# A graph network's second layer: one of five compares reads its names from PSUM instead of SBUF

### What does this kernel compute?

```python
h = jnp.maximum(_layernorm(x, axis=-1), 0.0)
# _L1_gnn_ref(h, edge_attr_4, ...):
ss, vv = (s[src], v[src])                   # a row of 160 floats for every edge
...                                         # products with the edge's four factors, linear maps
m_agg = jax.ops.segment_sum(m, dst, num_segments=n)
h = jnp.concatenate([hs, hv.reshape(n, 3 * MUL1)], axis=1)
return x + jax.nn.relu(h)
```

### What does the change do?

Before the fifth compare of a turn VectorE copies the names of that tile from `arena` (SBUF) to `wanted`, a 128x128 piece of the PSUM tile `mixed`, waits for its own copy on a new semaphore, and compares from there. The diff also lets turns leave out one of the five fetched tiles, but with `SPARSE = None` no turn does: `picked` returns all five, and `weight` is 1 everywhere. `q` names the turn of the period to which a tile belongs; it differs from `p` only for tiles of the next turn.

```diff
+SPARSE, SPARED = None, 1
...
-        wanted_of = [early_named[:, i, :] for i in range(EARLY)] + [late_named]
+        wanted_of = [early_named[:, i, :] for i in range(EARLY)] + [wanted]
...
+            late_copied = sem(L + "late_copied")
...
+            def picked(p):
+                return [i for i in range(NP) if not (p == SPARSE and i == SPARED)]
+
+            def turn_after(p, it):
+                return (p + 1) % PERIOD if p >= 0 else 0 if it == LEAD - 1 else -1
...
+            def weight(p, i):
+                return 2 if p == SPARSE and i == SPARED + 1 else 1
...
-                        others |= {j for v, j in PICKS if v == u}
+                        others |= {PICKS[i][1] for i in picked(p) if PICKS[i][0] == u}
...
-                def compare(f, i, nxt, s):
+                def compare(f, i, nxt, q, s):
...
                     wide = [P, NT, P]
+                    if i >= EARLY:
+                        nc.vector.tensor_copy(wanted, late_named).then_inc(late_copied, 1)
+                        dve.wait_ge(late_copied, f + (nxt + 1))
                     nc.vector.tensor_tensor(match[MATCH_OF[i]][:], wanted_of[i].unsqueeze(1).to_broadcast(wide),
                                             node_id_sb[:].unsqueeze(2).to_broadcast(wide),
-                                            ALU.is_equal).then_inc(match_done, 1)
+                                            ALU.is_equal).then_inc(match_done, weight(q, i))
...
-                    nc.vector.tensor_reduce(g[:, slot(p, u, j), :], banks[:, BANK_OF[i], 0:2 * D].rearrange("p (h c) -> p c h", h=2),
-                                            AXX, ALU.add).then_inc(found_copied, 1)
+                    nc.vector.tensor_reduce(g[:, slot(q, u, j), :], banks[:, BANK_OF[i], 0:2 * D].rearrange("p (h c) -> p c h", h=2),
+                                            AXX, ALU.add).then_inc(found_copied, weight(q, i))
```

More of the change, by code:

```diff
@@ L654, in edge_layer, with picks_at @@
             pass_of = {}
-            def picks_at(o, s, ahead):
+            def picks_at(o, s, p, it, ahead):
                 u, nxt = (o + ahead) % UNROLL, (o + ahead) // UNROLL
@@ L660, in picks_at @@
                     return []
-                return [(i, nxt) for i in range(NP) if PICKS[i][0] == u]
+                q = turn_after(p, it) if nxt else p
+                return [(i, nxt, q) for i in picked(q) if PICKS[i][0] == u]
+            def picked(p):
+                return [i for i in range(NP) if not (p == SPARSE and i == SPARED)]
+            def turn_after(p, it):
+                return (p + 1) % PERIOD if p >= 0 else 0 if it == LEAD - 1 else -1
             def exists(i, s):
                 return s is None or s < GROUPS and PICKS[i][1] < tiles_of(s)
+            def weight(p, i):
+                return 2 if p == SPARSE and i == SPARED + 1 else 1
             def fetched(s):
@@ L989, in compare @@
                         dve.sem_inc(match_done, 1)
+                        dve.sem_inc(late_copied, 1)
                         return
@@ L995, in compare, with join @@
                     wide = [P, NT, P]
+                    if i >= EARLY:
+                        nc.vector.tensor_copy(wanted, late_named).then_inc(late_copied, 1)
+                        dve.wait_ge(late_copied, f + (nxt + 1))
                     nc.vector.tensor_tensor(match[MATCH_OF[i]][:], wanted_of[i].unsqueeze(1).to_broadcast(wide),
                                             node_id_sb[:].unsqueeze(2).to_broadcast(wide),
-                                            ALU.is_equal).then_inc(match_done, 1)
-                def join(f, p, i, nxt, s):
+                                            ALU.is_equal).then_inc(match_done, weight(q, i))
+                def join(f, i, nxt, q, s):
                     if not exists(i, s):
@@ L1085, in stage @@
                             for u in range(2):
-                                for i, nxt in picks_at(0, s, u):
-                                    compare(f, i, nxt, s + u)
+                                for i, nxt, q in picks_at(0, s, p, it, u):
+                                    compare(f, i, nxt, q, s + u)
                     live = s is None or s < GROUPS
@@ L1095, in stage @@
                         if s == 0:
[L1096 to L1101, removed]
+                            for i, nxt, q in picks_at(o, s, p, it, 0):
+                                join(f, i, nxt, q, s)
+                        for i, nxt, q in picks_at(o, s, p, it, 2) if live else []:
+                            compare(f, i, nxt, q, None if s is None else s + 2)
+                        for i, nxt, q in picks_at(o, s, p, it, 1) if live else []:
+                            join(f, i, nxt, q, None if s is None else s + 1)
                     if live:
@@ L1177, in aggregate @@
                             pe.wait_ge(row_landed[p], 16 * P * e + 16 * P)
-                        if not own_weights and (o % UNROLL, j) in PICKS:
-                            pe.wait_ge(found_copied, NP * f + (PICKS.index((o % UNROLL, j)) + 1))
+                        if not own_weights:
+                            for i in picked(p):
+                                if PICKS[i] == (o % UNROLL, j):
+                                    pe.wait_ge(found_copied, NP * f + (i + 1))
                         if own_weights and j in (a for a, b in CHUNKS):
@@ L1205, in find0, with find @@
                     last.then_inc(found, 1)
-                def find(f, i, nxt, s):
+                def find(f, i, nxt, q, s):
                     if not exists(i, s):
@@ L1216, in find @@
                                                 start=(t == 0), stop=(t == NT - 1))
-                    last.then_inc(found, 1)
+                    last.then_inc(found, weight(q, i))
                 def lin2(f, end):
@@ L1234, in stage @@
                             pe.wait_ge(split_ready, 1)
[L1235 to L1238, removed]
+                            for i, nxt, q in picks_at(o, s, p, it, 0):
+                                find(f, i, nxt, q, s)
+                        for i, nxt, q in picks_at(o, s, p, it, 1) if s is None or s < GROUPS else []:
+                            find(f, i, nxt, q, None if s is None else s + 1)
                     elif o == 1:
```

### What did one profiled run look like?

The page is one execution under the profiler, slowest core; times in us unless marked ns, Lnnn a source line. Parts: engine busy times, 40 slices in busy tenths (PEclk is TensorE's granted clock), DMA queues, the critical chain, the costliest instruction groups (busy, mean ns, idle before and its releaser), DMA issues.

```text
span 1930.6 us, 57886 instructions
## 1 busy us (share of the span) xinstructions
PE 1743.2 (90%) x16272; PEld 1517.5 (79%) x16272; DVE 1610.8 (83%) x2961; ACT 180.1 (9%) x390; POOL 1423.8 (74%) x1439
## 2 busy tenths in 40 slices
PE   8989898989888888899975999999999999999997
PEld 6667676767767676667645999999999989999897
DVE  7888787878787878878888998988888888988886
ACT  5100000010010100000032000000000000000000
POOL 4677777777777777777755777777777777777774
PEclk9899999999999999999976999999999999999998
DMA  8344343444343433333323332323232232322323
GB/s 268 107 104 106 104 106 104 106 105 105 94 115 95 105 104 105 105 104 105 103 65 96 78 75 72 76 66 77 69 75 75 69 79 67 78 71 75 76 69 92
DMA packets 110507, 181.05 MB, mean 94 GB/s; under 512 B 30328, under 2 KB 74992, under 8 KB 110016
## 3 DMA queue, kind: packets, MB, share of 16 engines
q0 software_dynamic: 67440, 115.19, 24.8%
q1 hardware_dynamic: 35592, 59.07, 9.8%
q10 hardware_dynamic: 7112, 2.94, 0.7%
HBM read 170.04 MB, written 7.05 MB: 92 GB/s over the span
## 4 chain that ended last, share of the span: by engine, by line
PE 44%; POOL 21%; issue 12%; ACTq 9%; DVE 8%; DMA 3%; ACT 2%; DVEq 1%; POOLq 0%
POOL g L848 21%; PE sums L1204 10%; ACTq L733 8%; PE sums L1190 8%; PE w_ps L1158 7%; PE w_ps L1215 6%; PE hid_ps L1144 5%; PE sums L1225 4%; DVE match L996 2%; PE sums L1194 2%; DMA g<-node_table 1%; ACTq L730 1%; DMA g<-node_table,src 1%; ACT arena L874 1%; DVE arena L1042 1%
## 5 line engine op out<-in xcount | busy, mean ns | idle before, releaser
L848 POOL DMA_INDIRECT g<-node_table,src x1394 | 1398.1, 1003 | 452.3 <-issue 409.2
L1215 PE MATMUL w_ps<-split,match 128*128 128x320 f32 x3600 | 565.4, 315 | 6.1 <-DVE match L996 6.0
L1215 PEld LDWEIGHTS w_ps<-split,match 128*128 128x128 f32 x3600 | 538.2, 190 | 7.1 <-DVE match L996 7.1
L996 DVE TENSOR_TENSOR match<-hid_ps,node_id_sb 128x3200 fp32r<-128x3200 f32 x116 | 399.0, 3459 | 7.7 <-ACT hid_ps L894 7.5
L1042 DVE TENSOR_TENSOR arena<-w_ps,g 128x384 f32<-128x384 f32 (+3 forms) x693 | 298.2, 458 | 54.7 <-PE w_ps L1158 38.4
L1158 PE MATMUL w_ps<-fc_sb,arena 64*128 64x224 f32 x1612 | 223.6, 384 | 96.0 <-ACT arena L874 54.6
L1194 PE MATMUL sums<-g,sel 128*128 128x160 f32 x1612 | 247.8, 303 | 42.8 <-DMA g<-node_table,src 34.8
L1190 PEld LDWEIGHTS sums<-arena,sel 128*32 128x32 f32 x6448 | 200.3, 112 | 107.1 <-issue 68.6
L1158 PEld LDWEIGHTS w_ps<-fc_sb,arena 64*128 64x128 f32 x1612 | 173.2, 195 | 129.9 <-DVE arena L1036 76.8
L968 DVE TENSOR_TENSOR sel<-mixed,sh 128x896 f32<-128x896 f32 x232 | 251.7, 1085 | 26.9
L1194 PEld LDWEIGHTS sums<-g,sel 128*128 128x128 f32 x1612 | 227.1, 190 | 54.1 <-issue 25.9
(11 more groups left out here) (108 smaller groups left out, 699.4 us busy)
## 6 DMA issues: line engine op xcount, KB each, us to landing
g<-node_table SPq DMA_DIRECT2D x2304, 0.6 KB
g<-node_table ACTq DMA_DIRECT2D x2304, 0.6 KB
arena<-edge_feat_dram SPq DMA_DIRECT2D x60, 512.0 KB
g<-node_table,src POOLq DMA_INDIRECT x1394
named<-src_rows_dram SPq DMA_DIRECT2D x30, 320.0 KB
X<-x_dram SPq DMA_DIRECT2D x5, 400.0 KB, 6.6
named<-src_rows_dram SPq DMA_DIRECT2D x30, 64.0 KB
sh<-edge_sh_dram SPq DMA_DIRECT2D x1, 1624.0 KB
```

The costliest lines, as they stand in the source:

```text
L848: nc.gpsimd.indirect_dma_start(out=g[:, slot(p, u, j), :], out_offset=None, in_=table[layer], in_offset=bass.IndirectOffsetOnAxis(ap=src[: ...
L996: nc.vector.tensor_tensor(match[MATCH_OF[i]][:], wanted_of[i].unsqueeze(1).to_broadcast(wide), node_id_sb[:].unsqueeze(2).to_broadcast(wid ...
L1215: last = nc.tensor.matmul(banks[:, BANK_OF[i], 0:2 * D], match[MATCH_OF[i]][:, t, :], split[:, t, :], start=(t == 0), stop=(t == NT - 1))
```

### What were the times without the change?

| what | value |
|---|---|
| median of 3 runs | 1931.6 us (1929.72 to 1934.15) |
| the profiled execution | 1932.38 us, its span 1930.6 us |
| TensorE (PE) busy | 1743.2 us, 90% |
| VectorE (DVE) busy | 1610.8 us, 83% |
| GpSimd (POOL) busy | 1423.8 us, 74% |
| ScalarE (ACT) busy | 180.1 us, 9% |
| chain that ended last, by engine | PE 44%, POOL 21%, issue 12%, ACTq 9%, DVE 8% |

### What happened to the run time?

Change in run time: -1.1%.

| | kernel before | changed kernel |
|---|---|---|
| median | 1931.96 us (1929.72 to 1934.15, 4 runs) | 1910.55 us (1908.95 to 1913.89, 4 runs) |
| ratio to before | 1 | 0.9891, 95% interval 0.9872 to 0.9911 |
| profiled execution, its span | 1932.38 us, 1930.6 us | 1908.95 us, 1907.1 us |
| GpSimd busy | 1423.8 us | 1349.8 us |

The change saves 21.4 us, not the 39 us of the forecast, and the time lies above the range.

The account below looks back on a forecast made before the run. It took POOL's back-to-back gathers to bound layer two, with PE the bound after the change; 1931.6 us less 42.8 us of PE waiting plus 4 us for late rows and the copy gave 1893 us, range 1881 to 1908.

Parts of the forecast that it names:

- the 39 us of the forecast: Whole kernel: the predicted saving, 42.8 us of waiting taken off and 4 us given back, from 1931.6 to 1893 us.
- the range: Whole kernel: the changed kernel's time was expected between 1881 and 1908 us.
- This cause: Layer two: GpSimd's gather stands still while VectorE compares two SBUF operands, 72 us of standstill over 606 gathers.
- the row that it rested on: Layer two timeline: gather beside the compare from arena, 3.79 us against 0.95 us, said to end when that compare ends.
- nearly 2.8 us: Layer two: the gather's standstill in each of the 27 turns, given for 72 us in all.
- The new bound: Layer two: POOL would need 760 us, below PE's 794, so PE becomes the bound.
- The step that failed: Layer two, before the aggregation: PE's 42.8 us of waiting comes off, less 4 us for late rows and the copy.
- The cap: Layer two: the gain is limited to PE's 46 us of idle time, not 72 us.
- The copy: VectorE, each turn: 128x128 copy with hand-over costs 0.4 us, 11 us in 27 turns, mostly off the path.

Follow-up runs that it names:

- The version without either wait: Changed kernel with the ScalarE queue's rows issued earlier in layer two (16 instead of 12 in two turns, none instead of 8 in the last): 1879.0 us, ratio 0.9742.
- the one without it: Kernel before with node numbers in PSUM for the fifth compare, no copy in the turns, and rows issued earlier: 1880.5 us, ratio 0.9750.

### Why the direction was right and the gain only half of what was forecast

**What the change did.** In layer two GpSimd issued gathers back to back and set the pace. Once a turn VectorE's fifth compare read both operands from SBUF, and the gather beside it took 3.1 to 4.3 us instead of 0.95 us. With one operand in PSUM no gather of the changed kernel is longer than 0.99 us, and GpSimd's busy time fell by 74 us. This cause was forecast, with 72 us for its size, and it is shown from four sides: with the copy made but the compare left on SBUF the gathers' mean went back to 1069 ns and the time to 1933.2 us; with the other operand, the node numbers, in PSUM instead of the names it was 1908.5 us, as in the changed kernel (1910.6 us); with two compares a turn from SBUF there were two long gathers a turn and 2001.1 us; and the diff's other edits have no part in it, since the kernel with the node numbers in PSUM does not have them and ends at the same time. The Trainium skill, page "SBUF — State Buffer", section "Who interferes with whom", has the rule: VectorE with two SBUF inputs contends with a GpSimd instruction that reads SBUF. This trace agrees, with 3.79 us beside 0.95 us. The same section infers that such a compare should leave the making of DMA descriptors alone; here the instruction that was held was the indirect DMA's own, so on that point the measurement decides.

**A detail that was wrong.** The forecast let the long gather end with the compare. In the row that it rested on the compare ends at 1327.40 us and the gather at 1328.22 us, 0.8 us later: it is held until the compare is over and then still has most of its own 0.95 us to do. All 27 long gathers of the stretch end 0.81 to 0.83 us behind their compare. The forecast's "nearly 2.8 us" a turn does not follow from its 72 us in 27 turns (2.7 us); the 27 gathers took 74.2 us more than 0.95 us each, 2.75 us a turn. The sum did not hang on either.

**The new bound.** It was forecast that not all 72 us would reach the end, because TensorE would become the bound. That was right: GpSimd's waits for TensorE rose from 4.3 to 40.6 us. In the chain of work that ended last, followed back through layer two, GpSimd's gathers held 47.6% before and are not among the twelve largest parts after, while the row transfers of the ScalarE queue grew from 3.5 to 10.4%.

**The step that failed.** The forecast took all 42.8 us of TensorE's waits before the aggregation as recoverable and gave back only 4 us for rows that still come late and for the copy. The mechanism was right, and this term was too small. The waits that stayed are 21.8 us, 19.5 of them for one tile that the ScalarE queue fetches row by row. 21.8 - 4 = 17.8 us is the shortfall, 39 - 21.4 = 17.6 us. The profile before gave that tile 6.1 us of waits, a lower bound, since the gathers' own delay hid the rest. When turns became shorter, the queue's chain did not: in the last turn of each three ScalarE takes TensorE's result, the queue issues 24 rows at 0.45 us, ScalarE does a cast, and the queue issues 8 more rows. Before, that ran from 1323.61 to 1340.23 us, after from 1318.29 to 1334.93 us, 16.6 us both times, and in the shorter turn TensorE is there first. Two pairs of lines of the kernel before show it, the two ends of that chain, and the wait for that tile in the first period, in which no gather was late:

```profile
1323.61 0.38 ACT L880 ACTIVATE lin_sb<-sums 80x256 f32<-80x256 f32 x1 [17.88 <-PE sums L1225]
...
1337.12 3.11 ACTq L733 DMA_DIRECT2D g<-node_table  x8
```
```profile
1156.47 1.79 PE L1194 MATMUL sums<-g,sel 128*128 128x160 f32 x12
1160.80 0.54 PE L1194 MATMUL sums<-g,sel 128*128 128x160 f32 x2 [2.54 <-DMA g<-node_table]
```

With no late gather in front of it TensorE already waited 2.54 us for that tile. Nine periods of that are 23 us, near the 19.5 us that stayed. The term should have come from there or from the chain's length, not from the sum of the waits so far.

**The proof.** With eight of those rows moved to the two turns before, where the queue stood idle for 4.2 us in each, the changed kernel took 1879.0 us. With that tile left to GpSimd it took 1880.3 us. With four rows more in the late turn it took 1936.5 us, more than before the change. The same early rows without the change gave 1930.0 us, a ratio of 1.0000: the two waits lay side by side, and only the longer one counted.

**The cap was too low as well.** The forecast capped the gain at TensorE's 46 us of idle time. The version without either wait gained 50 us and left TensorE idle for 5.6 of 780 us. The rest came out of TensorE's busy time: 141.2 ns for a matmul instead of 143.1, about 10 us in 27 turns. Part of this is the clock. Behind some stalls the granted clock was for a while at the lower of its two levels (0.66 in the 3.4 us behind one of them, 1.00 up to it), and the 50 matmuls of the fetch then took 8.6 to 9.2 us instead of 7.60 us. Between 1080 and 1860 us there were four such groups before the change (5.6 us too much), six after it (8.7 us), none with the rows early. In the kernel before, the clock is not the whole of it: with the rows early but the change left out there was one such group, and a matmul still took 143.0 ns. The mean of a matmul did not move between the kernel before and the changed one (143.1 and 143.0 ns), so on balance it adds nothing to the shortfall.

**The copy.** It was forecast at 0.4 us a turn and mostly off the path. It takes 0.27 us, with its hand-over 0.3 us. Made alone, with the compare left on SBUF, it cost 2.5 to 7.5 us together with the diff's other edits; of two kernels bound by TensorE, the one with it took 1879.0 us and the one without it 1880.5 us.

**Left open.** Why the copy alone costs a part of its length while GpSimd sets the pace was not tried further. Nor does any run show why the clock fell behind six of eight like stalls and not behind the other two, or what the rest of the longer matmuls of the kernel before is.

### What carries over to other kernels?

Where GpSimd issues gathers, look for a single long one beside a VectorE instruction with both operands in SBUF; moving either operand to PSUM frees it, and the small one (here 25 columns, copied once) will do. Before summing up what a removed wait returns, measure every other producer that feeds the same consumer from its own start to its own end, and ask whether it still arrives in time in the shorter turn. A repair that gives nothing today (the early rows, ratio 1.0000) can be worth more than the one that was looked for, once the wait beside it is gone.

### What did the runs show of the hardware?

- A compare of 128x3200 takes the same 3.45 to 3.49 us whether its operands lie in SBUF or PSUM; only GpSimd's gather beside it knows the difference, 0.95 us or 3.1 to 4.3 us. The held gather ends 0.81 to 0.83 us behind the compare, though it began anywhere from 0.01 to 1.23 us behind the compare's start.
- An SBUF-to-PSUM copy of 128x128 on VectorE takes 0.27 us, and beside 27 of them no gather was longer than 0.99 us.
- Six of eight TensorE stalls of 2.1 to 2.5 us were followed by a stretch at the lower clock, and 50 matmuls of the fetch then took 8.86 to 9.16 us instead of 7.60 us; with stalls of 4.0 to 4.6 us it was eight of eight, and 9.13 to 9.95 us.
- Single rows fetched from the ScalarE queue were issued every 0.45 us (24 in 10.83 us).
